# A text encoder layer with a product-key lookup: the second patch tile becomes the first dense tile, and the last tile is gathered

### What is the reference?

```python
h = concat([tok(x), txt], axis=1)                     # 16 x (16 + 128) tokens of 128
h = h + attn(layernorm(h))                            # causal, per batch entry
q_tok = layernorm(h)
qh = q_tok @ Wq.T + bq                                # 8 heads x 2 halves x 64
sub_scores = einsum('nhcf,hcef->nhce', qh, keys)      # 128 keys per half
s, idx = top_k(sub_scores, 8)
all_scores, all_idx = sums and pairs of the two halves
best_s, best_pos = top_k(all_scores, 8)
indices = take_along_axis(all_idx, best_pos)          # 64 experts per token
w_down, w_up = w_down_embed[indices], w_up_embed[indices]
vals = gelu(einsum('nd,nhkd->nhk', q_tok, w_down)) * softmax(best_s)
h = h + einsum('nhk,nhkd->nd', vals, w_up)
```

### What does the change do?

The second patch tile (step 1) becomes the first dense tile, and dense steps are now 1, 4, 7, 10, 13 and 16. Step 17, the last text, is gathered. There are still twelve gathered and six dense tiles, and TILES, GROUPS and the spreading tables WEIGHTS, HOTS, PRODUCTS, WEIGHED and SUM stay as they were. The quarters move to other slots: the first gathered step of a group takes the last quarter of one tile and the first two of the next, the second takes two and the first of the tile searched in the step before, and the dense step two. In step 17, 12 of the last dense tile's 16 chunks of one-hots and weights are done; the tail has the other four, all products and all sums, and again six quarters. The four quarters of the last gathered tile are in it. The result of a gathered tile is taken at other places of a step. The diff leaves out the loads and stores, which follow the new order.

```diff
@@ -236,27 +236,38 @@
         def tile(i, j):
-            return PATCH_TILES + i * GATHERED + j
+            return 1 + i * GATHERED + j
         def gathers(i):
-            return GATHERED if i < GROUPS - 1 else 0
+            return GATHERED if i < GROUPS - 1 else TILES - 2 - i * GROUP
+        def quarter(t, q):
+            return t, t % GATHERED, q
         def quarters(i, j):
+            t = 2 * i
             if j == 0:
-                return [(tile(i - 1, 0), 0, 2), (tile(i - 1, 0), 0, 3), (tile(i - 1, 1), 1, 0)]
-            return [(tile(i - 1, 1), 1, q) for q in (1, 2, 3)]
+                return [quarter(t - 1, 3) if i > 0 else None, quarter(t, 0), quarter(t, 1)]
+            return [quarter(t, 2), quarter(t, 3), quarter(t + 1, 0)]
         def quarters_dense(i):
-            return [(tile(i - 1, 0), 0, 0), (tile(i - 1, 0), 0, 1), None]
-        LAST = [(tile(GROUPS - 2, 0), 0, q) for q in (2, 3)] + [(tile(GROUPS - 2, 1), 1, q) for q in range(QUARTERS)]
+            return [quarter(2 * i - 1, 1), quarter(2 * i - 1, 2), None] if i > 0 else [None] * 3
+        LAST = ([quarter(GATHERED_TILES - 2, q) for q in (2, 3)]
+                + [quarter(GATHERED_TILES - 1, q) for q in range(QUARTERS)])
         def stored(t):
             n = t // GATHERED
-            return 16 * (P // PATCHES + n - 1) if n else 0
+            return 16 * (n + (P // PATCHES - 1 if n and t % GATHERED == 0 else 0))
+        def stored_dense(i):
+            return 16 * (i + P // PATCHES - 1) if i else 0
         @block.sync
         def _(sp):
...
@@ -541,24 +552,23 @@
                     ins.then_inc(s_scal, 1)
             def dense_step(i):
-                f = i * GROUP + 2
-                step(f, quarters_dense(i), dense=i, ahead=(f + 1, None, f - 1) if gathers(i) else None)
+                f = i * GROUP + 1
+                step(f, quarters_dense(i), patch=None if i else 1, dense=i, ahead=(f + 1, None, f - 1))
             def gathered_step(i, j):
-                f = i * GROUP + 3 + j
+                f = i * GROUP + 2 + j
                 front = spread(copy_weights, i, WEIGHTS[j], j * sum(WEIGHTS[0]))
                 back = spread(gelu_dense, i, PRODUCTS) if j else nothing
                 def work(place):
                     front(place)
                     back(place)
-                step(f, quarters(i, j), work=work, ahead=(f + 1, None, f - 1))
+                step(f, quarters(i, j), work=work, ahead=(f + 1, None, f - 1) if f < TILES - 1 else None)
             act.wait_ge(s_fold, 1)
             nc.scalar.copy(mt[:].rearrange("p c n -> p (c n)"), A[:].rearrange("p a n -> p (a n)")).then_inc(s_fold_c, 1)
             project(0, patch=0)
             step(0, [None] * 3, patch=0, ahead=(1, 1))
-            step(1, [None] * 3, patch=1, ahead=(2, None, 0))
             for i in range(GROUPS):
                 dense_step(i)
                 for j in range(gathers(i)):
@@ -566,10 +576,10 @@
             i = GROUPS - 1
             for n, (t, j, q) in enumerate(LAST):
                 gelu(t, q)
-                if n < 2:
-                    copy_weights(i, range(n * CHUNKS // 2, (n + 1) * CHUNKS // 2))
-                elif n < 4:
-                    gelu_dense(i, range((n - 2) * SLICES // 2, (n - 1) * SLICES // 2))
+                if n == 0:
+                    copy_weights(i, range(sum(WEIGHTS[0]), CHUNKS))
+                elif n < 3:
+                    gelu_dense(i, range((n - 1) * SLICES // 2, n * SLICES // 2))
                 scale_up(t, q)
         @block.vector
...
@@ -777,6 +787,8 @@
                 layernorm(q2[:] if dense is not None else qin[:, t % QIN_BUF, :], resid, s_q2)
                 hots(2)
                 weighs(2)
+                if after_output:
+                    after_output()
                 if ahead:
                     normalize(*ahead)
                 if three[2]:
@@ -823,24 +835,25 @@
             def result_dense(i):
                 dve.wait_ge(s_sum_p, i * SLICES + SLICES)
                 if i > 0:
-                    dve.wait_ge(s_outd, i * 16)
+                    dve.wait_ge(s_outd, stored_dense(i))
                 nc.vector.tensor_copy(resd[:], X[:, 0, 0:D]).then_inc(s_resd, 1)
             def dense_step(i):
-                f = i * GROUP + 2
-                step(f, f % 2, None, quarters_dense(i), dense=i,
-                     ahead=(f + 1, (f + 1) % 2, None) if gathers(i) else None, before=1,
-                     at_start=(lambda: result(tile(i - 1, 1) - GATHERED)) if i > 0 else None)
+                f = i * GROUP + 1
+                step(f, f % 2, None, quarters_dense(i), patch=None if i else 1, dense=i,
+                     ahead=(f + 1, (f + 1) % 2, None), before=0)
             def gathered_step(i, j):
-                f = i * GROUP + 3 + j
+                f = i * GROUP + 2 + j
+                t = 2 * i
                 step(f, f % 2, tile(i, j), quarters(i, j),
-                     before=j - 1 if j else None,
+                     before=tile(i, 0) % GATHERED if j else None,
                      hots=spread(one_hots, i, HOTS[j], j * sum(HOTS[0])),
                      weighs=spread(weigh, i, WEIGHED) if j else nothing,
-                     ahead=(f + 1, (f + 1) % 2, None),
+                     ahead=(f + 1, (f + 1) % 2, None) if f < TILES - 1 else None,
                      at_start=(lambda: result_dense(i - 1)) if j == 0 and i > 0 else None,
-                     at_middle=(lambda: result(tile(i - 1, 0))) if j == 0 else None)
+                     after_output=(lambda: result(t - 1)) if j == 0 and i > 0 else None,
+                     at_middle=(lambda: result(t)) if j else None)
             nc.vector.memset(ones[:], 1.0)
             nc.vector.memset(ones_b[:], 1.0).then_inc(s_ones, 1)
@@ -862,7 +875,6 @@
             nc.vector.tensor_copy(h0[:, 1, :], ACC[:, 0, :]).then_inc(s_emb_read, 1)
             dve.wait_ge(s_emb_read, 1)
             step(0, 0, 0, [None] * 3, patch=0, ahead=(1, 1, 1))
-            step(1, 1, 1, [None] * 3, patch=1, ahead=(2, 0, None), before=0)
             for i in range(GROUPS):
                 dense_step(i)
                 for j in range(gathers(i)):
@@ -871,16 +883,15 @@
             for n, (t, j, q) in enumerate(LAST):
                 dots(t, j, q)
                 if n == 0:
-                    result_dense(i - 1)
+                    softmax(TILES - 1, wts[:, (GATHERED_TILES - 1) % GATHERED, :])
+                    one_hots(i, range(sum(HOTS[0]), CHUNKS))
+                elif n < 3:
+                    weigh(i, range((n - 1) * SLICES // 2, n * SLICES // 2))
                 if n == 2:
                     result(t - 1)
-                if n < 2:
-                    one_hots(i, range(n * CHUNKS // 2, (n + 1) * CHUNKS // 2))
-                elif n < 4:
-                    weigh(i, range((n - 2) * SLICES // 2, (n - 1) * SLICES // 2))
                 factors(t, j, q)
             result_dense(i)
-            result(tile(i - 1, 1))
+            result(GATHERED_TILES - 1)
         @block.tensor
         def _(pe):
@@ -1074,12 +1085,12 @@
                     last.then_inc(s_lots_p, 1)
             def dense_step(i):
-                f = i * GROUP + 2
-                step(f, None, quarters_dense(i), spread(sums, i - 1, SUM) if i > 0 else nothing, dense=i,
-                     ahead=(f + 1,) if gathers(i) else None)
+                f = i * GROUP + 1
+                step(f, None, quarters_dense(i), spread(sums, i - 1, SUM) if i > 0 else nothing,
+                     patch=None if i else 1, dense=i, ahead=(f + 1,))
             def gathered_step(i, j):
-                f = i * GROUP + 3 + j
+                f = i * GROUP + 2 + j
                 counts, start = WEIGHTS[j], j * sum(WEIGHTS[0])
                 front = spread(weights, i, counts, start)
                 back = spread(products, i, PRODUCTS) if j else nothing
...
@@ -1102,20 +1113,19 @@
             pe.wait_ge(s_tok, 48)
             project(0, 0)
             step(0, 0, [None] * 3, nothing, patch=0, ahead=(1, 1))
-            step(1, 1, [None] * 3, nothing, patch=1, ahead=(2,))
             for i in range(GROUPS):
                 dense_step(i)
                 for j in range(gathers(i)):
                     gathered_step(i, j)
             i = GROUPS - 1
-            pe.wait_ge(s_topk, i * GROUP + 3)
+            pe.wait_ge(s_topk, TILES)
             for n in range(len(LAST)):
-                if n < 2:
-                    weights(i, range(n * CHUNKS // 2, (n + 1) * CHUNKS // 2))
-                elif n < 4:
-                    products(i, range((n - 2) * SLICES // 2, (n - 1) * SLICES // 2))
-                else:
-                    sums(i, range((n - 4) * SLICES // 2, (n - 3) * SLICES // 2))
+                if n == 0:
+                    weights(i, range(sum(WEIGHTS[0]), CHUNKS))
+                elif n < 3:
+                    products(i, range((n - 1) * SLICES // 2, n * SLICES // 2))
+                elif n < 5:
```

(45 more changed lines are left out.)

### Where does the old version spend its time?

The page is one execution under the profiler, slowest core; times in us unless marked ns, Lnnn a source line. Parts: engine busy times, 40 slices in busy tenths (PEclk is TensorE's granted clock), DMA queues, the critical chain, the costliest instruction groups (busy, mean ns, idle before and its releaser), DMA issues.

```text
span 1186.7 us, 20906 instructions
## 1 busy us (share of the span) xinstructions
PE 959.8 (81%) x6361; PEld 730.6 (62%) x6361; DVE 918.9 (77%) x4795; ACT 554.0 (47%) x1427; POOL 799.8 (67%) x789
## 2 busy tenths in 40 slices
PE   6744676898976798988698977698988688987999
PEld 5423263677763677674567674467784467774777
DVE  1568889797789789679889689969688979599550
ACT  1003255566245657243756344647334565527570
POOL 1057777777777777777778776778775778775700
PEclk9956768898989799988898999789998799999999
DMA  2023343587754478745377754368764367773765
GB/s 85 2 65 98 104 149 104 154 266 247 235 151 122 136 243 262 232 147 153 98 249 250 226 184 132 98 221 270 225 191 121 105 222 257 240 238 98 246 209 154
DMA packets 98690, 207.46 MB, mean 175 GB/s; under 512 B 19473, under 2 KB 24338, under 8 KB 98578
## 3 DMA queue, kind: packets, MB, share of 16 engines
q0 software_dynamic: 36864, 100.71, 28.5%
q1 hardware_dynamic: 61138, 105.15, 26.6%
q10 hardware_dynamic: 576, 0.26, 0.1%
HBM read 204.87 MB, written 1.18 MB: 174 GB/s over the span
## 4 chain that ended last, share of the span: by engine, by line
PE 59%; DVE 25%; ACT 6%; issue 6%; POOL 3%; DMA 1%; ACTq 0%; DVEq 0%
PE X L954 16%; PE X L965 14%; PE ACC L920 10%; DVE stage L692 6%; PE A L941 5%; DVE stage L691 5%; PE A L1053 5%; DVE rows L607 3%; POOL rows L406 3%; DVE top_i L636 3%; ACT rows L446 2%; PE B L1029 2%; DVE top L633 1%; PE A L1054 1%; ACT gd L455 1%
## 5 line engine op out<-in xcount | busy, mean ns | idle before, releaser
L406 POOL DMA_INDIRECT rows<-in_table,idx x768 | 796.0, 1036 | 324.5 <-issue 233.3
L446 ACT ACTIVATE rows<-rows,vals 128x128 f32<-128x128 f32 x768 | 229.6, 393 | 10.5 <-DVE vals L615 10.5
L941 PE MATMUL A<-stage 64*128 64x128 f32 x1536 | 137.4, 336 | 108.7 <-issue 66.4
L954 PE MATMUL X<-q2Td,stage 128*128 128x128 f32 x1536 | 203.6, 294 | 19.6 <-ACT stage L465 19.3
L954 PEld LDWEIGHTS X<-q2Td,stage 128*128 128x128 f32 x1536 | 197.4, 207 | 30.3 <-issue 28.1
L920 PE MATMUL ACC<-rows,ident 128*128 128x512 f32 x384 | 198.6, 658 | 10.4 <-ACT rows L446 10.4
L941 PEld LDWEIGHTS A<-stage 64*128 64x128 f32 x1536 | 120.4, 235 | 127.8 <-issue 80.4
L965 PEld LDWEIGHTS X<-stage,gd 128*128 128x128 f32 x1536 | 174.8, 192 | 5.3 <-issue 5.3
L965 PE MATMUL X<-stage,gd 128*128 128x128 f32 x1536 | 176.8, 275 | 0.0
L465 ACT ACTIVATE stage<-X 128x512 f32<-128x512 f32 x192 | 114.0, 596 | 124.9 <-PE X L954 117.1
L703 DVE TENSOR_TENSOR gd<-gd,stage 128x512 f32<-128x512 f32 x192 | 125.6, 690 | 58.3 <-ACT stage L465 57.8
(11 more groups left out here) (151 smaller groups left out, 868.7 us busy)
## 6 DMA issues: line engine op xcount, KB each, us to landing
stage<-in_down_t SPq DMA_DIRECT2D x192, 256.0 KB, 4.2
stage<-in_up_t SPq DMA_DIRECT2D x192, 256.0 KB, 3.7
rows<-in_table,idx POOLq DMA_INDIRECT x768
h<-in_txt SPq DMA_DIRECT2D x16, 64.0 KB
gd<-in_patches SPq DMA_DIRECT2D x1, 768.0 KB
out<-res SPq DMA_DIRECT2D x10, 64.0 KB
gd<-in_wq_ffn SPq DMA_DIRECT2D x1, 512.0 KB, 6.0
gd<-in_keys SPq DMA_DIRECT2D x1, 512.0 KB, 6.5
```

The lines of the kernel that those rows point to most:

```text
L406: nc.gpsimd.indirect_dma_start(rows[:, k, :], None, table, bass.IndirectOffsetOnAxis(ap=idx[:, j, k:k + 1], axis=0)).then_inc(s_rows[c], 16)
L446: ins = nc.scalar.activation(up, up, ACT.Copy, scale=vals[:, k:k + 1])
L941: last = mm(A[:, 2 * (s % 2) + h, n * P:(n + 1) * P], hot_i[r, buf, n, :], hot_w[r, buf, n, :], start=True, stop=True)
L954: last = mm(X[:, s % 2, n * P:(n + 1) * P], w[:, n, :], q2Td[:], start=True, stop=True)
```

### What were the times without the change?

| what | value |
|---|---|
| time, median of 3 runs | 1186.26 us (1179.7 to 1186.57) |
| the profiled execution's own time | 1188.47 us |
| span of that execution in the trace | 1186.7 us |
| PE (TensorE matmul) busy | 959.8 us, 81% |
| DVE (VectorE) busy | 918.9 us, 77% |
| POOL (GpSimd) busy | 799.8 us, 67% |
| ACT (ScalarE) busy | 554.0 us, 47% |
| DMA bytes moved | 207.46 MB, mean 175 GB/s |
| chain that ended last, by engine | PE 59%, DVE 25%, ACT 6%, issue 6%, POOL 3% |

### Did it help?

The edit cost 0.7% of the run time.

The changed kernel takes 1192.12 us (median of 10 runs, 1187.02 to 1194.52); the kernel before, run beside it, takes 1184.03 us. The ratio is 1.007, with a 95% interval of 1.0048 to 1.0092: slower by a little, where 2 us less had been forecast. The profiled span is 1192.2 us against 1186.7.

A forecast was written before the change was run, and what follows sets the result against it. A chain of TensorE and VectorE was taken to set the middle's period of 182.6 us. Products begin at 1096, plus 85.5 and 3.5 gives 1185, less a little for a lighter first step: 1184 us, range 1169 to 1196.

The forecast's parts named there:

- The start: First steps: two steps without filling become one before the first dense tile, so everything up to step 16 comes 41 us earlier.
- The wait for the first tile's rows: Old step 2: part of it was this wait; after the change the rows have a whole gathered step to arrive.
- The middle: Five groups of three steps: nothing changes, each group keeps its load and the period stays 182.6 us.
- the shorter lag of the second gathered tile: Each group: the tighter lag stalls it by 3 us, total about 1200 us; slower outcome overall given 0.12.
- The end: Gathered step 17 and tail: the 41 us lead is nearly given back, products begin at 1096 against 1101.17 before.
- Step 17's search: Last step: done at 1076 us, a period after step 15's near 937, 41 us earlier and 2 us less without a following tile.
- Four chunks and a quarter before the products: After step 17's search: four chunks, their copies and the first quarter take about 20 us, to 1096.
- From the products to the end: Tail: the old 85.5 us with the same four phases, plus 3.5 us for one quarter more behind them.
- Another 1 us: First step: it is lighter, so a little comes off the sum of 1185, giving 1184.
- the late fetch: Tail: last tile's fetch, starting at 1076, becomes the chain's end, total about 1200 us; slower outcome overall given 0.12.

### Why was the prediction wrong?

The main cause: the change trades one step at the start for one at the end, and gets no time for it. At the start a step of 40.2 us went, and the first dense tile was ready 39.2 us earlier (147.78 to 108.57 us). At the end a gathered step came in that takes 60.5 us and takes only 24.9 us off the work before the last products (42.25 to 17.35 us); behind the first products 5.1 us are added. So from the scalars of the last dense tile (the values from which its one-hots are made) to the end the kernel takes 40.7 us more, 1.5 more than the start had saved. Another 4.0 us of the lead were lost on the way, as 35.25 us were left of it at these scalars. The profile is 5.5 us longer, and the runs 0.5 to 0.9%.

**The start, right but for 2 us.** "Everything up to step 16 comes 41 us earlier": it was 39.2 us at the first dense tile, 40.1 at the second and 38.3 at the fifth. The wait for the first tile's rows was gone, as forecast; it had been 1.1 us.

**The middle, right.** One period for each group of three steps: 182.8 us after, 182.6 before. The fear that the shorter lag of the second gathered tile would stall each group by 3 us did not come true.

**The end, the step that failed.** The prediction had seen that the added step nearly gives the lead back, and the mechanism was right; but it sized three terms of its sum too low, all in one direction (in the time of the profile):

- Step 17's search was to be done at 1076 us, by 41 us of lead and 2 us saved since no tile follows. Its last chunk's products started at 1079.70. The lead was 39.2, and nothing was saved: with no successor to prepare the step took 60.5 us, and its like three steps earlier (step 14), with one, took 60.7. VectorE did have less to do (54.0 us busy, against 56.5): in the earlier step it prepared the next tile shortly before its search. Without that it came to the search sooner, but then had to wait for TensorE's scores. The last of them was done 34.9 us after the step's start (1058.59 - 1023.67), and the second part of the search began 36.0 us after it, against 36.2. TensorE's granted clock was lower in the added step, 0.73 against 0.86, and its scores came 0.7 us later than in the earlier step. In the kernel before, the last dense step did gain from having no successor: 179.3 us since the dense tile before, against 182.1 a group earlier and 182.4 after the change. So the order gave up a saving where it existed and got none where it did not. This term is 3.7 us.
- Four chunks and a quarter before the products: 20 us forecast, 21.9 measured (1079.70 to 1101.56).
- From the products to the end: 85.5 + 3.5 = 89.0 us forecast, 90.6 measured.

These add up to 7.2 us, from the sum of 1185 to 1192.2. Another 1 us had been taken off by judgment. The size of the change, 0.7%, is within the 1% that was held likeliest; its direction is not the forecast one.

**What the 12 chunks bring in the added step: nothing.** With the chunks taken out of step 17 and put back into the tail, the kernel took 1193.27 us (ratio to the kernel before 1.0048, with them in the step 1.0070, and the intervals overlap). Step 17 fell to 37.0 us, the work before the products grew by 28.3 us, and from the last dense tile's scalars to the end it was 168.3 us against 168.5. So the filling did not fall into idle time. VectorE's one-hots are the first thing it costs: with 36 of the step's 48 pairs left out, the step was 9.6 us shorter and the kernel took 1181.66 us (0.9981 of the kernel before). The remaining 7 of the 16 us taken off VectorE did not show: in the step's chain TensorE's weight products and ScalarE's copies then took 40.9% of the time instead of 25.6%. TensorE's granted clock in the step was higher too, 0.84 instead of 0.73, and its share in the 9.6 us is not separated.

**The last 5 us.** The tail again has six quarters, but now one of them stands beside the weight chunks and five behind the first products, where before it was two and four. On TensorE, busy for 81 of 91 us there, one more quarter is a longer tail: the sums at the very end take 6.88 us instead of 3.45. Of the other 1.6 us, 1.1 are in the first half of the dense sums (15.4 us instead of 14.3), where slices of the second table came late. With the last tile's rows fetched earlier that half took 14.3 us again. With the chunks in the tail, and so four quarters behind the products, the whole stretch was 85.65 us, as before the change; but what was saved there came back ahead of the products (168.3 us in all against 168.5), so the place of this quarter is not what makes the kernel slower.

**The rival named in the prediction, the late fetch, was not the main cause.** VectorE waited 16.7 us for rows in the new tail. With the last fetch some 10 us earlier, it waited 6.8 us, and the kernel took 1192.64 us, 1.0049 of the kernel before where it had been 1.0070: some 2.5 us less, within the intervals. But the fetch lies close behind: its last rows were scaled at 1176.7, and TensorE was free for them at 1182.5. With one quarter moved out of the tail into step 16, VectorE waited 24.8 us for rows, the products broke off for it, and the kernel took 1197.16 us (1.0085).

What stays open: up to 2.7 us between the last dense tile's scalars and the end may hang on the fetch after all, as one pair of profiles has it; what the 6.8 us of waiting that were left are worth, no run shows. And the medians differ by 8.1 us where the profiles differ by 5.5; the lower end of the interval (0.48% of 1184, 5.7 us) is near the latter.

### What carries over to other kernels?

Before moving work into a step that "has to run anyway", look at which engine is busy in that step, and price the work there as if it stood alone: 12 chunks cost 23.5 us inside a step whose VectorE was 90% busy, and about the same outside. When a pipeline's order is turned so that a bare step at the start becomes a filled step at the end, write down both ends term by term; one row of a like step a period earlier (60.7 us) gives the new step's length (60.5) better than a guess at what its end may save. A wait seen on an engine is worth only what a run without it gives back: with 9.9 us of VectorE's 16.7 us for rows gone, at most some 2.5 us came back here, within the noise.

### What did the hardware show that was not expected?

The same first instructions take different times from one execution to the next. In the changed kernel's profile, the 32 matmuls that fold the keys took 6.45 us, about 202 ns each; in that of the kernel with fewer one-hots, whose start is the same program, they took 3.44 us, about 107 ns:

```profile
15.98 6.45 PE A L906 x32
```

```profile
13.87 3.44 PE A L906 x32
```

By the exponential of step 0 the second profile was 7.8 us ahead (61.79 against 69.57 us), 3.0 of it by these matmuls. That is about as much as the runs of one kernel differ (1187.02 to 1194.52 us). The granted clock from 12 to 24 us reads 1.00 in the slower case and 0.91 in the faster one, so that column does not explain it. The Trainium skill says in "TensorE: Matmul & The Clock Gate", Part 1, that a kernel's first matmuls run at the lower clock and that how many do so varies from run to run; the durations of this case are what that would give, the column of granted clock is not, and no run here settles it. For stages late in a program, differences inside one profile are therefore safer than differences of spans.
